# Routing of three batches one attention unit earlier, ahead of a mixture-of-experts layer

### What does this kernel compute?

```python
x = x + L0_xcond(layernorm(x), ctx, ctx, tau, delta, ...)   # 16 heads of 8, 77 keys
x = x + L0_ffn(layernorm(x), router_w, router_b, w1, b1, w2, b2)
...
# L0_ffn
logits = h @ router_w + router_b                  # 16 experts
topw, topi = top_k(softmax(logits), 4)
topw = topw / sum(topw)
out = sum over the 4 of topw * (gelu(h @ w1[e] + b1[e]) @ w2[e] + b2[e])
```

### What was edited?

Batches 0 and 1 are divided, summed, normed and routed one unit earlier than before: batch 0 in the unit of batch 1, batch 1 in that of batch 2; `rank` and `slots` follow at the start of the next unit. For that the epilogue of units 1 and 2 moves from steps 3.5, 7 and 7 to 0.2, 2 and 3. Batch 2 stays in the unit of batch 3, with `norm` later and the expert ends earlier on TensorE. The scatters are divided anew between GpSimd's reciprocal deviations. No operation is added or removed.

```diff
 ROUTED_PLACES = {
-    1: {("stats", 0): (0, 7.1, 0)},
-    2: {("norm", 0): (0, 0.5, 0), ("front", 0): (1.2, 0, 1.5), ("R", 0): (2.5, 2.5, 3), ("rank", 0): (3.5, 0, 0),
-        ("slots", 0): (0, 3.5, 0), ("stats", 1): (0, 7.1, 0)},
-    3: {("norm", 1): (0, 0.1, 0), ("front", 1): (0.5, 0, 1), ("R", 1): (1.5, 1.5, 2), ("rank", 1): (2.5, 0, 0),
-        ("slots", 1): (0, 2.5, 0), ("stats", 2): (0, 3.2, 0), ("norm", 2): (0, 3.4, 0), ("ends", 0): (6.5, 3.6, 0),
+    1: {("stats", 0): (0, 3.1, 0), ("norm", 0): (0, 4.1, 0), ("front", 0): (5, 0, 5), ("R", 0): (7, 7.9, 7.9)},
+    2: {("rank", 0): (0, 0, 0), ("slots", 0): (0, 0.1, 0), ("stats", 1): (0, 3.1, 0), ("norm", 1): (0, 4.1, 0),
+        ("front", 1): (5, 0, 5), ("R", 1): (7, 7.9, 7.9)},
+    3: {("rank", 1): (0, 0, 0), ("slots", 1): (0, 0.1, 0), ("stats", 2): (0, 3.2, 0), ("norm", 2): (0, 4.1, 0), ("ends", 0): (4.5, 3.6, 0),
         ("front", 2): (5.5, 0, 5.5), ("rows", 0): (0, 5.5, 0), ("values", 0): (0, 5.6, 0), ("R", 2): (7.2, 7.2, 7), ("rank", 2): (7.6, 0, 0),
         ("slots", 2): (0, 7.6, 0)},
 }
...
-EPILOGUE = {0: (3.5, 7, 7), (0, 3): (0.2, 3, 3), 2: (3.5, 5, 6), (2, 1): (0.9, 6, 6), (2, 2): (0.2, 2, 3), (2, 3): (0.5, 5, 5),
+EPILOGUE = {0: (0.2, 2, 3), (0, 3): (0.2, 3, 3), 2: (3.5, 5, 6), (2, 1): (0.9, 6, 6), (2, 2): (0.2, 2, 3), (2, 3): (0.5, 5, 5),
...
                 if (which, L, b) == ("in", 1, 1):
-                    routed_scatter(0, range(0, 7))
+                    routed_scatter(0, range(0, 6))
                 if (which, L, b) == ("in", 1, 2):
-                    routed_scatter(0, range(7, 16))
-                    routed_scatter(1, range(0, 4))
+                    routed_scatter(0, range(6, 16))
+                    routed_scatter(1, range(0, 5))
                 if (which, L, b) == ("in", 1, 3):
-                    routed_scatter(1, range(4, 16))
-                    routed_scatter(2, range(0, 7))
+                    routed_scatter(1, range(5, 16))
+                    routed_scatter(2, range(0, 4))
                 if (which, L, b) == ("in", 2, 0):
-                    routed_scatter(2, range(7, 16))
+                    routed_scatter(2, range(4, 16))
                     routed_scatter(3, range(0, 16))
```

### What did one profiled run look like?

The page is one execution under the profiler, slowest core; times in us unless marked ns, Lnnn a source line. Parts: engine busy times, 40 slices in busy tenths (PEclk is TensorE's granted clock), DMA queues, the critical chain, the costliest instruction groups (busy, mean ns, idle before and its releaser), DMA issues.

```text
span 878.1 us, 13152 instructions
## 1 busy us (share of the span) xinstructions
PE 681.2 (78%) x3874; PEld 443.6 (51%) x3874; DVE 575.5 (66%) x1924; ACT 348.0 (40%) x629; POOL 253.7 (29%) x304
## 2 busy tenths in 40 slices
PE   2678774698998785876758469679887778799998
PEld 1223332698997232344747355656554333356565
DVE  6655856466466566754554759887677667788654
ACT  6345432364564353433323222033232655532321
POOL 2240177751275645124070511320111110000000
PEclk9999976699999698777869779889999999899999
DMA  6256012454675312162031000113441201432340
GB/s 173 57 173 224 19 53 93 132 163 127 163 211 150 105 33 84 55 234 69 26 114 46 24 1 0 40 42 128 142 161 50 59 29 27 98 81 52 88 109 13
DMA packets 76527, 80.08 MB, mean 91 GB/s; under 512 B 9420, under 2 KB 63365, under 8 KB 75178
## 3 DMA queue, kind: packets, MB, share of 16 engines
q1 hardware_dynamic: 58922, 62.59, 24.6%
q0 software_dynamic: 5120, 10.50, 4.0%
q10 hardware_dynamic: 12416, 6.16, 2.5%
HBM read 49.99 MB, written 23.12 MB: 83 GB/s over the span
## 4 chain that ended last, share of the span: by engine, by line
PE 49%; DVE 26%; issue 8%; ACT 7%; POOL 5%; DMA 2%; ACTq 1%; SPq 1%; DVEq 0%; POOLq 0%
PE psum_all L956 5%; DVE s_nmx L1393 5%; PE psum_all L972 4%; PE psum_all L723 4%; PE psum_all L747 4%; PE psum_all L725 4%; PE psum_all L862 3%; PE psum_all L849 3%; PE psum_all L851 3%; PE psum_all L704 2%; ACT s_hT L2191 2%; POOL routed_x L2534 2%; PE psum_all L663 2%; PE psum_all L797 2%; PE psum_all L1048 2%
## 5 line engine op out<-in xcount | busy, mean ns | idle before, releaser
L2191 ACT ACTIVATE s_hT<-psum_all 77x1024 f32<-77x1024 f32 x96 | 96.0, 1018 | 45.7 <-PE psum_all L725 45.4
L2638 POOL TENSOR_SCALAR s_vare<-s_mv 128x4 f32<-128x4 f32 x40 | 11.9, 297 | 327.2 <-DVE s_mv L1280 320.0
L1393 DVE TENSOR_REDUCE s_nmx<-psum_all 128x4 f32<-128x308 f32 x192 | 83.2, 473 | 34.8 <-PE psum_all L704 33.0
L723 PE MATMUL psum_all<-s_t,s_ks 128*77 128x512 bf16 x192 | 83.4, 435 | 11.0 <-ACT s_hT L2191 7.6
L725 PE MATMUL psum_all<-s_t,s_ks 128*77 128x512 bf16 x192 | 82.7, 430 | 0.0
L704 PE MATMUL psum_all<-s_ks,s_t 128*128 128x308 bf16 x192 | 54.9, 328 | 35.7 <-DVE s_nmx L1393 19.9
L2548 POOL DMA_INDIRECT s_w<-routed_y,s_cT x64 | 62.4, 975 | 51.8 <-issue 51.8
L2534 POOL DMA_INDIRECT routed_x<-s_x_normed,s_cT x64 | 62.8, 981 | 42.3 <-DVE s_cT L1613 24.0
L747 PE MATMUL psum_all<-s_hT,s_v 77*32 77x512 f32 x384 | 57.3, 670 | 19.5 <-ACT s_hT L2191 19.5
L2296 ACT ACTIVATE s_hT<-psum_all,s_cols 128x128 f32<-128x128 f32 x188 | 51.2, 383 | 38.5 <-PE psum_all L956 34.3
L704 PEld LDWEIGHTS psum_all<-s_ks,s_t 128*128 128x128 bf16 x192 | 18.1, 101 | 90.3 <-DVE s_nmx L1393 57.3
(11 more groups left out here) (309 smaller groups left out, 1457.7 us busy)
## 6 DMA issues: line engine op xcount, KB each, us to landing
s_t<-q_parts SPq DMA_DIRECT2D x66, 128.0 KB, 2.9
routed_y<-s_hT ACTq DMA_DIRECT2D x22, 256.0 KB
s_ks<-s_att SPq DMA_DIRECT2D x72, 77.0 KB, 2.1
q_parts<-s_qparts SPq DMA_DIRECT2D x11, 384.0 KB, 2.3
s_arena<-in_w SPq DMA_DIRECT2D x2, 2048.0 KB, 11.9
s_arena<-choices SPq DMA_DIRECT2D x4, 1024.0 KB, 5.8
s_arena<-gates SPq DMA_DIRECT2D x8, 512.0 KB, 8.1
s_w<-gates SPq DMA_DIRECT2D x8, 512.0 KB, 8.2
```

The source lines that it names most:

```text
L723: pe.matmul(PS[0:SK, k + y, :], KS1[:, h, keys], T1[:, u % QS, h // HPG, :], start=True, stop=False)
L1393: read(job, dve.tensor_reduce(nmx[:, u % 2, i, HPG * g:HPG * g + HPG], PS[:, k, 0:HPG * SK].rearrange("p (h s) -> p h s", h=HPG), AX.X, AL ...
L2191: read(("S", L, b, p), nc.scalar.activation(Eexp[:, (PAIRS * u + p) % ES, :, :], PS[0:SK, k:k + 2, :], ACT.Exp))
```

### How long did it take before?

| | |
|---|---|
| time, median of 3 runs | 882.0 us (880.91 to 883.91) |
| the profiled execution | 880.02 us, span 878.1 us |
| TensorE busy | 681.2 us (78%) |
| VectorE busy | 575.5 us (66%) |
| ScalarE busy | 348.0 us (40%) |
| GpSimd busy | 253.7 us (29%) |

### What happened to the run time?

The kernel now needs 1.0% more time.

| | before | after |
|---|---|---|
| median of 10 runs each | 881.95 us | 891.12 us |
| lowest to highest | 879.04 to 885.57 us | 888.06 to 894.21 us |
| ratio, 95% interval | | 1.0101 (1.0081 to 1.0121) |
| profiled execution, span | 880.02, 878.1 us | 894.68, 892.6 us |
| TensorE / VectorE / ScalarE / GpSimd busy | 681.2 / 575.5 / 348.0 / 253.7 us | 695.6 / 575.2 / 347.7 / 254.1 us |

The profiled execution of after, at 894.68 us, lies above all ten runs in the table: 14.7 us above the one of before, where the medians differ by 9.2. The traces are used for where the time lies, the medians and ratios for how much it is.

The account below looks back on a forecast made before the run. Two paths were taken to bound the handover: GpSimd's scatters, and the output projection behind VectorE's divide. With 3 us lengthening, 3 us left in the fourth unit and 1.3 us fewer scatters, both end 5 to 6 us sooner: 876.5 us (871.5 to 881.5).

Parts of the forecast that it names:

- 2 to 3 us for the second unit: Second unit: lengthening allowed for taking in batch 0's work, where nothing of its routing stood before; 2 to 3 us.
- the third unit merely exchanges one batch for another: Third unit: batch 1's moved work takes the place of batch 0's, with no lengthening counted.
- an undisturbed unit: First attention layer: a unit without disturbance lasts 23.3 us, 2.9 us a step; four steps 11.6 us.
- The fourth unit's gain: Fourth unit: only batch 1's rank and slots stay, about 3 us; its residual sum comes at 129 instead of 133.86.
- 10 us sooner: GpSimd: batch 0's sum moves from step 7 to step 3, so its first scatter comes about 10 us sooner.
- where 1.3 was reckoned: GpSimd, end of the scatters: batch 1 has eleven left instead of twelve, 1.3 us less.
- A shift at the start of the routed layer lasts: Behind the handover TensorE works nearly without gaps, so the gain of 5 to 6 us should last.
- The way to slower: Second unit: early divide and routing hold up VectorE's and TensorE's queues 10.9 us, fourth regains some 6: 887 us; slower 0.09.

### Why was the prediction wrong?

- **Main cause: the order of ScalarE's queue.** A unit is the attention of one batch, in eight steps. The change puts ScalarE's copy of a batch's turned rows ahead of the unit's last two softmax exponentials, and the exponential of its routing weights ahead of the next unit's first. They waited 5.25 and 4.82 us in the second unit, 5.36 and 5.00 in the third. Behind the copy TensorE stood still 3.74 us for the softmax exponentials in each of the two units, and VectorE 8.3 us for the router's product. With only these pieces of ScalarE moved behind the softmax exponentials the time fell from 1.0101 to 0.9999 of before (881.42 us), and the end of the two units, from the sixth softmax exponential on, from 16.7 and 17.0 us to 10.5 and 11.8. The copies moved alone gave back 0.80%. The exponentials of the weights alone gave 0.35%, which is not clear of noise.
- **A wait on ScalarE is not yet a loss.** The kernel before had such waits too, 5.33 and 4.84 us in its third unit, and there TensorE, with products of other steps to do, never waited over 0.99 us. What is new in the change is that they stand at the end of a unit, where TensorE and VectorE ran dry behind them.
- **The step that failed: 2 to 3 us for the second unit**, allowed for taking in batch 0's sum, norm and routing. It grew by 14.4 us (22.55 to 36.99). With only the epilogue moved early it grew by 2.8 us, with the statistics and norm as well by 4.2: for these the allowance was near. The front and routing brought it to 35.5 us in a kernel that moved batch 0 alone. The allowance rested on no row and had no term for waits in the new place. With ScalarE's pieces moved the unit still grew by 6.0. It also holds the projection of the last batch's queries, another chain through TensorE, ScalarE and VectorE; what that adds was not tried.
- **The second step that failed: the third unit merely exchanges one batch for another.** It grew by 8.1 us (23.28 to 31.35). The 23.3 us that were taken for an undisturbed unit already held batch 0's norm and routing: with only rank and slots in it the unit took 17.7 us, 5.6 less. There the routing ran in the first steps, when the sum and its statistics were a unit old. Behind its own batch's early epilogue the unit took 30.7 us even with ScalarE's pieces moved, 13 more than 17.7, at a granted clock of 0.72 against 1.00.
- **The fourth unit's gain came out near its size by luck.** Taking batch 1's norm and routing out of it was reckoned to save about 8 us up to batch 2's sum (10.9 less 3 for rank and slots), with the divide and the projection behind it moving alike. From the unit's first softmax exponential to that sum it saved 13.0 us (21.64 to 8.60). From the sum to the projection it lost 4.8 (21.81 to 26.56), and from there to the first turned rows it won 0.8, so that 9.1 us were left. Between the sum and the projection VectorE waited 9.03 us for the router's product of batch 2, which was not moved to an earlier unit (only batches 0 and 1 were) but whose norm the change puts later; before, it waited 1.91:

```profile
146.97 0.22 DVE L1468 TENSOR_TENSOR s_lg<-psum_all,s_rows 128x64 f32<-128x64 f32 x1 [1.91 <-PE psum_all L777]
```

- **The gain was spent before it came.** Batch 0's first scatter began 2.5 us later, not 10 us sooner, and the first buffer's last scatter at 161.43 instead of 151.87. Even with ScalarE's pieces moved the second and third unit lost 13.5 us against 9.4 won in the fourth. There the first rows were turned 3.8 us later than before, and the layers behind took 2.9 us less in that execution, so the time came out even, not ahead.
- **What held.** After batch 2's reciprocal deviation the scatters of the first buffer ended 1.5 us sooner with eleven in place of twelve (14.13 against 15.59 us), where 1.3 was reckoned. A shift at the start of the routed layer lasts, at least at this size: the first rows were turned 15.0 us later, and the profiled execution was 14.7 us longer.
- **The way to slower was named at 887 us, with the wrong root.** It had VectorE and TensorE holding up the second unit by 10.9 us. They did stand still, but for what ScalarE's order held back: with ScalarE's pieces alone moved, TensorE's waits of 3.74 us were gone and VectorE's of 8.28 and 8.29 us fell to 3.14 and 4.40. The time was 4 us above that figure; the sum behind it had no loss in the third unit.
- **Open:** how much of the third unit's loss is the early epilogue's. With the epilogue alone moved the whole kernel already took 891.33 us, but there it met batch 0's routing in its former first steps, a collision that the change doesn't have. Batch 2's pieces in the fourth unit were left where they are in every run: with those of batches 0 and 1 moved VectorE still waited 8.28 us for batch 2's router product, and the stretch from batch 2's sum to the projection was still 4.0 us longer than before (25.79 against 21.81). The new shares of the scatters were not tried by themselves; in the change the first buffer's last scatter began 10.0 us before the projection, so they did not end last.

### What carries over to other kernels?

A piece put into another engine's in-order queue before its input is there costs as much as it holds up work that is ready behind it, and as the engines that need this work run dry, also on an engine that is busy only 39% of the span. When a chain of hand-offs is moved closer to its source, place its pieces on each engine behind the work that is already ready, and pieces that nobody needs soon (here the exponentials of the weights, used only in the next layer) at the very end. Price such a move by the waits of the whole chain in the new place, not by its busy time in the old one, and check that the stretch taken as undisturbed really is.

### What did the runs show of the hardware?

The granted clock made the waits dearer. In the second unit TensorE's mean granted clock was 0.96 before, 0.73 with the change and 0.91 when ScalarE's pieces were moved; its busy time there was 18.55, 27.06 and 21.57 us, the last two for nearly the same operations (x114 and x110). After the 3.74 us without work before 98.21 eight products of the values took 1.94 us, against 1.07 at 89.40 in the same unit: these are the two levels, 1.2 and 2.4 GHz. From 98.2 to 104.9, where TensorE worked without a gap, the granted clock was 0.50. The Trainium skill says in "Advanced Engine Details and Errata", section "Clock Domains", that on trn2 the array's clock is gated to 1.2 GHz when idle; the fall after this wait agrees. But the clock didn't go by the waits of 3.74 us alone: in the execution of the change it was 0.75 already ahead of the second unit's sixth exponential, against 0.95 in the kernel with ScalarE's pieces moved, where nearly the same operations stand (x66 and x64).
